# FFN norm moved off VectorE, q squared in halves, and setup work at the ends of stages placed elsewhere

**Profile.** How to read it: one execution, slowest core, us unless ns; L and a number is a source line. 1 busy time by engine, 2 the same in 40 slices (tenths; PEclk the granted TensorE clock), 3 DMA queues, 4 the chain that set the end, 5 groups by cost and what they waited for, 6 DMA issues and landing times. The chain is left out here.

```text
span 4113.1 us, 109635 instructions
## 1 busy us (share of the span) xinstructions
PE 3725.7 (91%) x42284; PEld 2920.0 (71%) x42284; DVE 3281.0 (80%) x4472; ACT 2477.7 (60%) x3301; POOL 2737.1 (67%) x2200
## 2 busy tenths in 40 slices
PE   5998886699999999999999999999999999999996
PEld 3776664577777777777777777777777777777774
DVE  4666664788888888888888888888888888888884
ACT  2555554466666666666666666666666666666663
POOL 2454641577676767676767677777777777777772
PEclk9999998899999999999999999999999999999998
DMA  1121111222223222232222232222322223222222
GB/s 41 57 71 71 66 64 44 58 66 65 52 67 91 70 54 63 56 96 69 59 60 59 66 93 65 59 59 61 96 67 54 64 52 103 55 71 52 64 55 62
DMA packets 157178, 267.01 MB, mean 65 GB/s; under 512 B 32062, under 2 KB 51644, under 8 KB 152380
## 3 DMA queue, kind: packets, MB, share of 16 engines
q1 hardware_dynamic: 157116, 266.19, 24.0%
HBM read 44.81 MB, written 26.21 MB: 17 GB/s over the span
## 5 line engine op out<-in xcount | busy, mean ns | idle before, releaser
L814 POOL TENSOR_TENSOR st_qk_rot<-st_qk_rot,st_qk_sq 128x1024 f32<-128x1024 f32 x384 | 920.8, 2403 | 837.3 <-DVE st_qk_sq L711 837.3
L454 PE MATMUL st_ps<-st_wqkv,st_xs 128*128 128x512 f32 x3456 | 950.6, 410 | 72.0 <-issue 36.3
L454 PEld LDWEIGHTS st_ps<-st_wqkv,st_xs 128*128 128x128 f32 x3456 | 609.1, 189 | 241.8 <-issue 96.6
L834 POOL TENSOR_TENSOR st_qk_rot<-st_qk_rot,st_rn 128x1024 f32<-128x1024 f32 x384 | 722.7, 1903 | 15.1
L562 ACT ACTIVATE st_qk_sq<-st_ps 128x1024 f32<-128x1024 f32 x384 | 393.9, 1026 | 538.4 <-PE st_ps L454 537.7
L693 DVE TENSOR_REDUCE st_nt<-st_qk_sq 128x16 f32<-128x1024 f32 x384 | 465.8, 1213 | 251.7 <-ACT st_qk_sq L562 251.6
L711 DVE TENSOR_TENSOR st_qk_sq<-st_ps,st_rot 128x512 f32<-128x512 f32 x768 | 490.3, 678 | 0.0
L697 DVE TENSOR_TENSOR st_qk_rot<-st_ps,st_rot 128x1024 f32<-128x1024 f32 x384 | 466.1, 1214 | 9.4 <-PE st_ps L469 9.4
L469 PE MATMUL st_ps<-consts_sb,st_qk_rot 128*128 128x128 f32 x3072 | 402.4, 274 | 29.8 <-DVE st_hid L794 16.8
L469 PEld LDWEIGHTS st_ps<-consts_sb,st_qk_rot 128*128 128x128 f32 x3072 | 356.0, 141 | 95.9 <-DVE st_hid L794 36.6
L462 PEld LDWEIGHTS st_ps<-st_oT,st_wo 128*128 128x128 f32 x3072 | 369.3, 192 | 68.8 <-issue 68.2
(11 more groups left out here) (141 smaller groups left out, 6636.2 us busy)
## 6 DMA issues: line engine op xcount, KB each, us to landing
st_v_bd<-st_v_tok SPq DMA_DIRECT2D x1152, 128.0 KB, 2.4
st_v_bd<-st_v_tok SPq DMA_DIRECT2D x672, 64.0 KB, 2.1
wqkv_parts<-at_w_parts SPq DMA_DIRECT2D x18, 1024.0 KB, 4.6
st_wqkv<-wqkv_parts SPq DMA_DIRECT2D x18, 1024.0 KB, 7.1
at_w_raw<-in_wqkv SPq DMA_DIRECT2D x18, 512.0 KB, 5.2
rotary_tables<-at_rot SPq DMA_DIRECT2D x6, 512.0 KB, 3.4
st_rot<-rotary_tables SPq DMA_DIRECT2D x24, 128.0 KB, 2.4
st_wo<-in_wo SPq DMA_DIRECT2D x6, 512.0 KB, 4.3
```

The lines of the kernel that those rows point to most:

```text
L454: last = pe.matmul(out[:, c * 512:(c + 1) * 512], xs[:, x_part, t * P:(t + 1) * P], rhs, start=(n == 0), stop=(n == len(PASSES) - 1))
L814: pool.tensor_tensor(qk_rot[:, cols], qk_rot[:, cols], qk_sq[:, cols], ALU.add).then_inc(rot_done[a], 1)
L834: pool.tensor_tensor(view, view, rn[:, par, heads_of(a)].unsqueeze(2).to_broadcast([P, HEADS, DH]), ALU.mult).then_inc(normed[a], 1)
```

**Starting point.**

- time, median of 3 runs (lowest, highest): 4111.85 us (4109.37, 4114.33)
- profiled execution's own time: 4116.39 us
- its span: 4113.1 us
- busy: TensorE (PE), VectorE (DVE), GpSimd (POOL), ScalarE (ACT): 3725.7, 3281.0, 2737.1, 2477.7 us
- 1000 to 3900 us, all in the local stack: busy PE, DVE, POOL, ACT: 2731.24, 2483.51, 2123.11, 1846.51 us
- mean granted TensorE clock, share of full speed: 0.983
- first and last square of q or k in the stack (line 562): at 736.3 and 4014.4 us
- gain times rstd on VectorE, line 681: 1780 ns each, once a unit
- add of epsilon on VectorE, line 753: 627 ns each, once a unit
- half and bias on VectorE, line 768: 505 ns each, once a unit
- GpSimd's last product of the norm, line 849: 1284 ns each, once a unit
- clearing k_bd and v_bd on VectorE, lines 657 and 658: 7.31 and 6.88 us, once

**Reference program.**

```python
mod = (silu(c) @ wmod).reshape(8, 6, 1, -1)        # sa, ca, ga, sb, cb, gb
h = layernorm(x) * (1 + ca) + sa
x = x + ga * causal_attention(h, Wq, Wkv, Wo)
h = layernorm(x) * (1 + cb) + sb
for i in range(6):                                  # the local stack
    h = local_attn(shift_tokens(h), ...) + h        # 16 heads of 64, l2norm of q and k, rotary, windows of 32
    h = ffn(shift_tokens(h), ...) + h
x = x + gb * h

def ffn_layer(x, g, bln, W1, b1, W2, b2):
    mu = x.mean(-1, keepdims=True)
    var = ((x - mu) ** 2).mean(-1, keepdims=True)
    xn = (x - mu) / jnp.sqrt(var + 1e-05) * g + bln
    hg = xn @ W1 + b1
    a, gate = jnp.split(hg, 2, -1)
    return a * jax.nn.gelu(gate, approximate=False) @ W2 + b2
```

**Change tried.** In the local stack, the add of epsilon on VectorE becomes a ScalarE Identity with a bias, which reads the PSUM bank. The product of x - mean with rstd moves from VectorE to GpSimd as a fifth operation in its chain, and the gain, the factor 0.5 (put into ln_g once) and the bias become one ScalarE activation in tile 1, ahead of the hidden layer. ScalarE squares q in two instructions, the first after the first 512 columns of the product. When the stack starts, GpSimd clears v_bd and releases `ready["o"]`, VectorE clears the shift column first and k_bd after the first remainders, TensorE waits for neither, the filler stands ahead of the waits, and the qkv weights are loaded ahead of the small tensors and the rotary tables. In the attention stage, VectorE's 116 filler instructions are placed in three parts of 50, 25 and 41 ahead of three waits.

```diff
@@ -56,12 +56,13 @@
 C_EPS = C_KONE + 1
-C_END = C_EPS + 1
...
-AT_FILL = {"act": 156, "dve": 116}
+C_LNEPS = C_EPS + 1
+C_END = C_LNEPS + 1
...
+AT_FILL = {"act": 156, "dve": (50, 25, 41)}
 ST_FILL = {"pe": 60, "act": 22, "dve": 8}
...
@@ -251,12 +254,13 @@
         carry_in = [sem("carry_in0"), sem("carry_in1")]
-        zeroed, rot_in = sem("zeroed"), [sem(f"rot_in{t}") for t in range(TILES)]
+        zeroed, shift_zeroed, v_zeroed, rot_in = sem("zeroed"), sem("shift_zeroed"), sem("v_zeroed"), [sem(f"rot_in{t}") for t in range(TILES)]
...
         qk_ready = [ready["q"], ready["k"]]
+        q_half = sem("q_half")
@@ -267,7 +271,7 @@
         gelu_ready = sem("gelu_ready")
-        ff_gain, ff_newton, pool_own = sem("ff_gain"), sem("ff_newton"), sem("pool_own")
+        halved, ff_newton, pool_own = sem("halved"), sem("ff_newton"), sem("pool_own")
@@ -326,9 +330,6 @@
             def _(sp):
-                for dst, src in ((ln_g, "ln_g"), (ln_b, "ln_b"), (b1[:, :, :].rearrange("p l c -> p (l c)"), "b1"), (b2, "b2")):
-                    sp.dma_start(dst[:, :], w[src]).then_inc(small_in, 16)
@@ -409,10 +410,12 @@
+                for kind in "qkv":
+                    load_wqkv(0, kind)
+                for dst, src in ((ln_g, "ln_g"), (ln_b, "ln_b"), (b1[:, :, :].rearrange("p l c -> p (l c)"), "b1"), (b2, "b2")):
+                    sp.dma_start(dst[:, :], w[src]).then_inc(small_in, 16)
                 for t in range(TILES):
                     load_table(0, t)
-                for kind in "qkv":
-                    load_wqkv(0, kind)
                 load_wo(0)
@@ -423,9 +426,7 @@
             def _(pe):
-                pe.wait_ge(zeroed, 2)
...
-                pe.sem_inc(ready["o"], 2)
+                fill_block(pe, filled, ST_FILL.get('pe', 0))
@@ -454,6 +455,8 @@
                                                          start=(n == 0), stop=(n == len(PASSES) - 1))
+                                    if kind == "q" and c == 0:
+                                        last.then_inc(q_half, 1)
                             elif kind == "z":
@@ -528,14 +531,14 @@
-                loop(pe, unit, ST_FILL.get('pe', 0))
+                loop(pe, unit)
...
                 act.preload_act_table_set(EXP_LN_SET)
-                act.wait_ge(small_in, 64)
-                act.wait_ge(zeroed, 3)
+                fill_block(act, filled, ST_FILL.get('act', 0))
+                act.wait_ge(shift_zeroed, 1)
@@ -549,6 +552,7 @@
                 round_half(0, 0, 1)
+                act.wait_ge(small_in, 64)
@@ -556,10 +560,19 @@
-                            act.wait_ge(qk_ready[a], n)
+                            if a == 0:
+                                act.wait_ge(q_half, n)
+                            else:
+                                act.wait_ge(ready["k"], n)
                             if not (start and n < 2):
                                 act.wait_ge(rot_done[a], n - 1)
-                            act.activation(qk_sq[:, cols_of(a)], slot_of("qk"[a], 0, t), ACT.Square).then_inc(squared[a], 1)
+                            if a == 0:
...
+                                act.activation(qk_sq[:, 0:512], slot_of("q", 0, t)[:, 0:512], ACT.Square)
+                                act.wait_ge(ready["q"], n)
+                                act.activation(qk_sq[:, 512:INNER], slot_of("q", 0, t)[:, 512:INNER], ACT.Square).then_inc(squared[0], 1)
+                            else:
+                                act.activation(qk_sq[:, cols_of(1)], slot_of("k", 0, t), ACT.Square).then_inc(squared[1], 1)
@@ -587,6 +600,8 @@
                             act.wait_ge(ready["tk"], n - 1)
+                            if start and n == 2:
+                                act.wait_ge(zeroed, 1)
                             src = slot_of("tk", d1, t1).rearrange("p (c n) -> p c n", n=P)
@@ -631,13 +646,20 @@
+                            act.wait_ge(ready["m2"], units_done(u, -2))
+                            if alive(u, -3):
+                                act.wait_ge(ff_newton, units_done(u, -3, 5, 4))
+                            act.activation(var[:, :], slot_of("m2", -2, 0)[:, 0:N], ACT.Identity, bias=ln_eps).then_inc(taken["m2"], 1)
                             act.wait_ge(taken["m2"], units_done(u, -2))
-                            if alive(u, -3):
-                                act.wait_ge(ff_xn, units_done(u, -3))
                             act.activation(rstd[:, :], var[:, :], ACT.Ln).then_inc(ff_rstd, 1)
...
+                            act.wait_ge(halved, 1)
+                            act.wait_ge(ff_newton, units_done(u, -2, 5, 4))
+                            act.activation(xc[:, :], xc[:, :], ACT.Identity, bias=column(ln_b, P, layer_of(u, -2)),
+                                           scale=column(ln_g, P, layer_of(u, -2))).then_inc(ff_xn, 1)
                             for j in range(HC):
@@ -649,16 +671,13 @@
-                loop(act, unit, ST_FILL.get('act', 0))
+                loop(act, unit)
...
-                dve.memset(k_bd[:, :, :, :], 0.0).then_inc(zeroed, 1)
-                dve.memset(v_bd[:, :, :, :, :], 0.0).then_inc(zeroed, 1)
-                dve.memset(xT[HIGH, :].rearrange("p (b n) -> p b n", n=XW)[:, :, 0:1], 0.0).then_inc(zeroed, 1)
-                dve.wait_ge(small_in, 64)
-                dve.wait_ge(zeroed, 3)
+                dve.memset(xT[HIGH, :].rearrange("p (b n) -> p b n", n=XW)[:, :, 0:1], 0.0).then_inc(shift_zeroed, 1)
+                dve.wait_ge(shift_zeroed, 1)
@@ -669,17 +688,15 @@
                 remainder_half(0, 0, 1)
+                dve.memset(k_bd[:, :, :, :], 0.0).then_inc(zeroed, 1)
+                dve.wait_ge(small_in, 64)
+                dve.tensor_scalar(ln_g[:, :], ln_g[:, :], 0.5, None, ALU.mult).then_inc(halved, 1)
...
                         d2, t2 = divmod(t - 2, TILES)
-                        if t == 1 and alive(u, -2):
...
-                            dve.wait_ge(ff_rstd, units_done(u, -2, 2, 1))
-                            dve.scalar_tensor_tensor(xc[:, :], xc[:, :], column(ln_g, P, layer_of(u, -2)), rstd[:, :],
-                                                     ALU.mult, ALU.mult).then_inc(ff_gain, 1)
                         def rotate(a):
@@ -748,10 +765,6 @@
                                               ALU.subtract).then_inc(taken["m1"], 1)
-                        if t == 0 and alive(u, -2):
-                            dve.wait_ge(ready["m2"], units_done(u, -2))
-                            dve.tensor_scalar(var[:, :], slot_of("m2", -2, 0)[:, 0:N], LN_EPS, None,
-                                              ALU.add).then_inc(taken["m2"], 1)
                         if t == 2 and alive(u, -2):
@@ -762,11 +775,6 @@
                             dve.sem_inc(x_done, 1)
-                        if t == 1 and alive(u, -2):
...
-                            dve.wait_ge(ff_newton, units_done(u, -2, 4, 3))
-                            dve.tensor_scalar(xc[:, :], xc[:, :], 0.5, column(ln_b, P, layer_of(u, -2)), ALU.mult,
-                                              ALU.add).then_inc(ff_xn, 1)
                         d3, t3 = divmod(t - 3, TILES)
@@ -799,6 +807,10 @@
+                pool.memset(v_bd[:, :, :, :, :], 0.0).then_inc(v_zeroed, 1)
+                pool.wait_ge(v_zeroed, 1)
+                pool.sem_inc(ready["o"], 2)
                 pool.wait_ge(small_in, 64)
@@ -836,7 +848,7 @@
-                            chain = units_done(u, -2, 4, 0)
+                            chain = units_done(u, -2, 5, 0)
                             pool.wait_ge(ff_rstd, units_done(u, -2, 2, 1))
@@ -844,8 +856,8 @@
                                 .then_inc(ff_newton, 1)
-                            pool.wait_ge(ff_newton, chain + 2)
-                            pool.wait_ge(ff_gain, units_done(u, -2))
+                            pool.tensor_tensor(xc[:, :], xc[:, :], rstd[:, :], ALU.mult).then_inc(ff_newton, 1)
+                            pool.wait_ge(ff_newton, chain + 3)
                             pool.tensor_tensor(xc[:, :], xc[:, :], xc2[:, :], ALU.mult).then_inc(ff_newton, 1)
@@ -1310,6 +1322,7 @@
                 dve.memset(wqk[:, :, :, :], 0.0).then_inc(spread, 1)
+                fill_block(dve, filled, AT_FILL["dve"][0])
                 dve.wait_ge(w_in, 80)
@@ -1328,6 +1341,7 @@
                 dve.tensor_tensor(silu[:, 1, :], cT[:, :], silu[:, 0, :], ALU.mult).then_inc(silu_ready, 1)
+                fill_block(dve, filled, AT_FILL["dve"][1])
                 dve.wait_ge(mod_ready, 1)
@@ -1366,6 +1380,8 @@
+                    if isinstance(b, int) and b == -1:
+                        fill_block(dve, filled, AT_FILL["dve"][2])
                     dve.wait_ge(normed[second], count(b, d, 1, 0))
@@ -1474,7 +1490,7 @@
-                loop(dve, batch, AT_FILL.get('dve', 0))
+                loop(dve, batch)
```

More of the change, by code:

```diff
@@ L111, in shape_constants @@
     c[:, C_EPS] = ATT_EPS * (row % 32 == 8)
+    c[:, C_LNEPS] = LN_EPS
     return c
```

(7 more changed lines are left out.)

**Predicted.** It took TensorE and VectorE holding each other in the local stack as the bound, with some 4 us of idle TensorE a unit to win. Terms 100 + 12 + 9 = 121 us gave 3990 us, range 3930 to 4045.

**Effect.** New time over old: 0.972, so faster.

The changed kernel took 3998.41 us (median of 4 runs, 3993.93 to 4002.27) where the kernel before took 4113.09 us beside it (4109.37 to 4114.35): 114.7 us or 2.8% less, ratio 0.972 (95% interval 0.9708 to 0.9732). The profiled execution has a span of 4000.5 us against 4113.1.

The account below looks back on a forecast made before the run.

Parts of the forecast that it names:

- the start of the attention stage: Ahead of the attention loop: VectorE's 11.3 us there would be mostly hidden, 9 us gained.
- The stack's term: Local stack, 48 units: halved q square and moved norm save 2.1 us a unit, about 100 us.
- the one of its start: Start of the local stack: clearing, filler and small loads out of TensorE's way, 12 us gained.
- the parts add: Local stack: savings from the halved q square and the moved norm were summed, in all 2.1 us a unit.
- the gain operation is worth little: Tile 1 on VectorE: the 1.78 us of gain mostly filled a gap, so moving it is worth little.
- GpSimd's chain has room for a fifth operation: FFN norm in the local stack: GpSimd's fifth operation, about 1.3 us, fits in its slack.
- The 0.4 us of the halves: q square in the local stack: first half squared under the second product, about 0.4 us gone in three tiles.
- the loss in tile 2: Tile 2: ScalarE comes late from its table load, so the second square instruction costs some 0.2 us.
- about 1 us: Tile 1: of TensorE's 1.65 us wait for the z update before the hidden product, about 1 us goes.
- transfers of weights and tables limit: Stack start: with clearing, filler and small loads out of the way, these transfers set the start; 12 us counted.
- The strongest way to the other side: Loop bodies meet instruction fetches, or GpSimd's chain holds ScalarE: 1 us a tile more, 4180 us; slower overall 0.04.

**Why the prediction was right, and which of its terms were not.**

The forecast was 3990 us, within 3930 to 4045, and clearly faster; measured were 3998.4 us against 4113.1, ratio 0.972 (0.9708 to 0.9732). It summed 100 us in the local stack, 12 at its start and 9 at the start of the attention stage. The traces show 85.8, 18.2 and 9.8 us. The stack's term was 14 us too large and the one of its start 6 us too small, so that the total of 121 us came near the measured 114.7 in part by errors that cancel.

**The main cause: VectorE's cycle paces the tiles, and it was shortened in two places.** The next tile's q product waits until VectorE has added z to x; VectorE then waits for ScalarE's square of q, and TensorE waits for VectorE again. With q in halves the square ends 2.30 us after the product's start where it was 2.71. With the norm on ScalarE and GpSimd, VectorE is busy for 3151.4 us, and for 3270.2 us when the norm alone is put back on it. The unit of four tiles fell from 69.0 to 67.2 us, 87 us over 48 units, at a granted clock of 1.00 of full speed before and after. With both parts undone and all the rest of the change kept, the kernel took 4082.9 us (before it 4115.3) and a unit 69.0 again. With the halves alone added to that it took 4047.5 us (unit 68.2), with the norm's move alone 4031.8 us (unit 68.0). The halves are worth 0.79 us a unit and the norm's move 1.03, each the same with or without the other.

**That the parts add was right in the sum and not tile by tile.** In tile 0 each part alone takes the tile from 15.48 to about 15.06 us and both only to 14.92, since TensorE's own work fills it then: TensorE was busy for 14.68 us of a tile 0 of 15.47 before and is busy for 14.89 of 14.92 after. In tile 1 the halves alone bring nothing (20.92 us), because the gain operation stood in the gap that they shorten; once that is off VectorE they bring 0.26 us there (20.25 with q whole, 19.99 in halves).

**That the gain operation is worth little was right.** It was said to fill mostly a gap of VectorE. Put back alone, its 1.78 us cost 0.54 us a unit (4021.6 us for the kernel, against 3998.4). That GpSimd's chain has room for a fifth operation was right too: ScalarE stood still for GpSimd's last product of the norm for 6.9 us in all 48 units together.

**The stack's term was too large: 2.1 us a unit forecast, 1.8 measured.** The 0.4 us of the halves was right where it acts (tile 3: 15.30 to 14.88), and so was the loss in tile 2 in its direction, but it was 0.1 us and not 0.2. The sum comes out at 2.1 with 0.4 us in each of tiles 0, 1 and 3, 0.63 us in tile 0 and 0.51 us in tile 1 for the norm, less 0.2 us in tile 2. So tile 0 was to give 1.03 us, and there it failed: it gave 0.56 us, and then TensorE's own work filled it. Tile 1 gave 0.93 us, about as forecast. Of TensorE's wait ahead of the hidden product "about 1 us" was to go; 0.7 did (75.9 us to 43.2 over 46 times).

**The start of the stack: 12 us forecast, 18.2 measured, and the step "transfers of weights and tables limit" was wrong.** In both kernels TensorE's filler sets the start. Before, it stood behind the wait for the clearing, which ended at 723.8 us, and the first product started at 733.35. After, it begins when the stage does, at 696.8, and ends about at the first product, 706.35: 60 increments in 9.5 us, 0.16 us each. Without it TensorE waited for the weights' transfer and stood still for 14.1 us in place of 18.1, so the transfers were 4 us away from being the limit. The prediction read 726 us for the end of the remainders in the kernel before, where the row gives 725.3 (724.54 + 0.76); nothing hangs on it.

**The start of the attention stage: 9 us forecast, 9.8 measured, in part by luck.** The filler was said to be "mostly" hidden and is hidden fully: from the landing of the weights to the first copy after the modulation it took 20.2 us with the 116 increments in one place, 9.0 us with them in three, and 9.0 us without them. That is 11.2 us, of which the trace shows 9.8 only because the weights landed 1.5 us later in it. Leaving the filler out altogether gave 3997.1 us, the same as with it.

**The strongest way to the other side, instruction fetches, was a real price that this change did not pay.** With TensorE's 60 filler increments left out, the kernel took 4263.8 us: the instruction queue carried 434 packets in place of 38, and a unit took 73.4 us. Once a unit TensorE stood still for 3.6 us on average and then ran at half the clock for some 6 us. The change kept their number and moved only their place, and its loop fetched nothing between 1000 and 3800 us.

**What to carry to other kernels.**

When two engines hold each other in turn, read a tile's length from one start to the next, per kind of tile, and bound each saving by the other engine's own work in that kind: savings add until a tile is full, and an operation that runs in its engine's wait costs only what sticks out of it. Setup instructions, filler too, belong ahead of the wait that ends last, and not behind it. Ahead of a long loop their number can matter far more than their time, so look at the instruction queue's packets before any of them is taken out.

**What the runs showed of the hardware that had not been expected.**

- Sixty semaphore increments fewer ahead of TensorE's loop made it fetch about nine packets of 16.4 KB of code in each iteration, at 6.2 us a unit. During a wait of 3.18 us the granted clock fell to 0.50 of full speed and stayed there for 6.6 us, so such a wait costs itself and then slow products (six in 2.92 us, elsewhere 1.65). The same kind of filler on VectorE ahead of the attention loop, 116 increments, made no difference when left out (3997.1 us against 3998.4).
- A semaphore increment that nobody waits for takes about 0.16 us on TensorE (9.5 us for 60) and 0.10 us on VectorE (11.3 us for 116).
- ScalarE squares 128x512 from PSUM in 0.60 us and 128x1024 in 1.03 us, so cutting the operation in two costs 0.17 us of ScalarE; where the first half is hidden under the product the result still comes 0.41 us sooner.
